# Spreading the expert weights of a two-layer mixture kernel by DMA instead of by matmul

## What was changed

The weights, transposed to 16 rows of 512 tokens by TensorE as before, but in one part instead of a high and a low one, are stored to DRAM by the SP queue. For each slot a DMA then loads one row of 2 KB on all 128 partitions, into a ring of four SBUF buffers, and VectorE reads that buffer where it read bank 3. The selection matrix, its matmul, the split of the weights and its clearing are gone. Bank 3 holds the turned keys of the first attention, and in blocks 5 and 6 every second output group. The first attention and the routing's first steps move one slot ahead. The clears of the sorted rows are issued every fourth slot instead of eight in a row, and the pathway gathers at slots 2, 3, 5 and 6 of a block.

```diff
-XS, KEYS, TURNED, MIRROR, TOP, EXP, VALS, TOTAL, ... = (-39, -36, -35, -28, -27, -26, -24, -20, ...
-UNIT, BEST, MASK, GATE_EXP, WEIGH, W_HI, SPLIT, WT = -12, -11, -10, -9, -8, -7, -6, -5
+XS, KEYS, TURNED, MIRROR, TOP, EXP, VALS, TOTAL, ... = (-40, -37, -36, -29, -28, -27, -25, -21, ...
+UNIT, BEST, MASK, GATE_EXP, WEIGH, W_TOK, WT = -12, -11, -10, -9, -8, -7, -6
...
-        return bank[4] if b >= SECOND_BANK else bank[4 + k % 2]
+        return bank[(4, 3 if b >= SECOND_BANK else 5)[k % 2]]
...
-                i = turn(bank[6][:, col(j)], kT[:, col(j)])
+                i = turn(bank[3][:, col(j)], kT[:, col(j)])
...
-        def spread(n):
-            b, k = divmod(n, E0)
...
-            if n >= 1:
-                w.wait_ge(*z_made.at(n - 1, "z"))
-            e.matmul(bank[3], sel[:, k, :], wT[b % 2], start=True, stop=True).then_inc(
-                *spread_made.up(n, "z"))
...
         def scale_input(n):
             b = n // E0
-            w.wait_ge(*spread_made.at(n, "z"))
+            w.wait_ge(w_spread[n % W_RING], 16 * (n // W_RING + 1))
...
-            e.tensor_tensor(z[n % 3], x0T[b % 3], bank[3], ALU.mult).then_inc(*z_made.up(n, "z"))
+            e.tensor_tensor(z[n % 3], x0T[b % 3], w_all[n % W_RING], ALU.mult).then_inc(*z_made.up(n, "z"))
...
+        def store_weights(b):
+            w.wait_ge(*route_act.at(b, "wT"))
+            e.dma_start(w_rows[E0 * b:E0 * (b + 1), :], wT[b % 2]).then_inc(w_stored[b % 2], 16)
+
+        def spread_weight(n):
+            b = n // E0
+            w.wait_ge(w_stored[b % 2], 16 * (b // 2 + 1))
+            if n >= W_RING:
+                w.wait_ge(*z_made.at(n - W_RING, "z"))
+            e.dma_start(w_all[n % W_RING], w_rows[n:n + 1, :].broadcast_to([P, BLK])).then_inc(w_spread[n % W_RING], 16)
...
-        for g in range(END):
+        for g in range(WT, END):
+            due(g, WT, store_weights)
+            if 0 <= g - WT < NZ0:
+                spread_weight(g - WT)
...
-            if g % 16 >= CLEAR and 8 * (g // 16) + g % 16 - CLEAR < 2 * CLEARS:
-                clear(8 * (g // 16) + g % 16 - CLEAR)
+            if g >= 0 and g % 4 == 1 and g // 4 < 2 * CLEARS:
+                clear(g // 4)
```

More of the change, by code:

```diff
@@ L36 @@
 LO = 32
+W_RING = 4
 RSQRT_SEED = 0x5F3759DF
@@ L128 @@
 XS, KEYS, TURNED, MIRROR, TOP, EXP, VALS, TOTAL, O_TURNED, OUTS, SQUARE, LOGITS = (
-    -39, -36, -35, -28, -27, -26, -24, -20, -16, -15, -14, -13)
-UNIT, BEST, MASK, GATE_EXP, WEIGH, W_HI, SPLIT, WT = -12, -11, -10, -9, -8, -7, -6, -5
-PROD = (-34, -32, -31, -30)
-SUM = (-33, -31, -30, -29)
+    -40, -37, -36, -29, -28, -27, -25, -21, -16, -15, -14, -13)
+UNIT, BEST, MASK, GATE_EXP, WEIGH, W_TOK, WT = -12, -11, -10, -9, -8, -7, -6
+PROD = (-35, -33, -32, -31)
+SUM = (-34, -32, -31, -30)
 QT, SCORES, SOFT, PT, W_OUT, VT, PV, V_SPLIT, PROJ_OUT = 16, 19, 20, 21, 22, 22, 23, 24, 25
@@ L139 @@
 AW, MLP, TABLES, PARTS = 40, 89, 98, 129
-GATHER, CLEAR, CLEARS = 3, 8, 15
+GATHER, CLEARS = (2, 3, 5, 6), 15
 TILES_AT = (150, 189)
@@ L187, in build @@
     ident, ones, iota = const[:, 0:128], const[:, 128:256], const[:, 256:272]
-    sel_raw = whole("sel_raw", [P, E0])
     x1 = whole("x1", [P, NBATCH, P])
@@ L196, in build @@
     terms = [whole(f"terms{k}", [P, P, E0 // 2 + 1]) for k in range(2)]
-    wT = [whole(f"wT{k}", [P, BLK], F32R) for k in range(2)]
+    wT = [whole(f"wT{k}", [P, BLK])[0:E0, :] for k in range(2)]
     style = whole("style", [P, 2, NBATCH])
@@ L206, in build @@
              for k, byte in enumerate((*zh_byte, *zl_byte))]
-    sel = at(R, 0, "sel", [P, E0, P], F32R)
+    w_all = several(W_RING, R, 0, "w_all", [P, BLK])
     wqkv = [at(J, 0, f"wqkv{h}", [P, E0, 3, P], F32R) for h in ("hi", "lo")]
@@ L222, in build @@
     second_way, put, less, grown = several(4, J, 0, "gate", [P, TILES, E0])
-    whl = several(2, J, 0, "whl", [P, TILES, LO + E0])
     sn = at(J, 0, "sn", [P, E0])
@@ L349, in build @@
     sorted_rows = [nc.dram_tensor(f"sorted{k}", (SORTED_ROWS, ROW), F32, kind="Internal").ap() for k in range(2)]
+    w_rows = nc.dram_tensor("w_rows", (NBLK * E0, BLK), F32, kind="Internal").ap()
     pw_rows = nc.dram_tensor("pw_rows", (NBATCH, P, 2 * P), F32, kind="Internal").ap()
     planes = nc.dram_tensor("planes", (PAD_ROWS + 2 * NTOK, P), F32, kind="Internal").ap()
-    loaded = {n: semaphore("ld_" + n) for n in ("const", "p64", "p0", "sel", "x1", "p1", "tabs", "idval", "tok",
+    loaded = {n: semaphore("ld_" + n) for n in ("const", "p64", "p0", "x1", "p1", "tabs", "idval", "tok",
                                                 "pm64", "pm32", "p2")}
@@ L357, in build @@
     w_loaded = [semaphore(f"w_loaded{k}") for k in range(len(stage))]
+    w_stored = [semaphore(f"w_stored{k}") for k in range(2)]
+    w_spread = [semaphore(f"w_spread{k}") for k in range(W_RING)]
     ff_loaded = [semaphore(f"ff_loaded{k}") for k in range(E1)]
@@ L361, in build @@
     pw_stored = [semaphore(f"pw_stored{k}") for k in range(2)]
-    pw_loaded = [semaphore(f"pw_loaded{k}") for k in range(NBLK)]
+    pw_loaded = semaphore("pw_loaded")
     rows_zeroed = [semaphore(f"rows_zeroed{k}") for k in range(2)]
@@ L371, in build @@
     setup_dve = signal("setup_dve", *numbered("style", "squares", "added", "seed", ("n", 9), "sn",
-                                              "sig", "awmax", "awless", "awinv", "aw", "sel"))
+                                              "sig", "awmax", "awless", "awinv", "aw"))
     setup_act = signal("setup_act", "tanh", "awexp")
-    zeroed = signal("zeroed", "whl0", "whl1", "wT0", "wT1", "row")
+    zeroed = signal("zeroed", "row")
     weight_hi = signal("weight_hi", "w")
@@ L388, in build @@
     outs_act = signal("outs_act", *numbered(("s", 4), ("x", 4)))
-    route_act = signal("route_act", "square", "exp", "tok", "hi", "wT")
+    route_act = signal("route_act", "square", "exp", "tok", "wT")
     route_pe = signal("route_pe", "logits", "turned")
@@ L393, in build @@
         "log", ("top", 4), "top", ("idx", 4), "gate", "none", "less", "pick0", "pick1", "first", "second", "both", "put",
-        "mask", "weigh", "sum", "inv", "w", "lo"))
-    spread_made = signal("spread_made", "z")
+        "mask", "weigh", "sum", "inv", "w"))
     z_made = signal("z_made", "z")
@@ L484, in mix_bank @@
     def mix_bank(b):
-        return bank[3] if own_mix(b) else feat_bank(b)
+        return bank[1 if b == NBLK - 5 else 3] if own_mix(b) else feat_bank(b)
     def own_mix(b):
@@ L573, in keys_turned @@
             w.wait_ge(*keys_act.at(b, "k3"))
-            if b > 3:
-                w.wait_ge(*attn_dve.at(b - 4, "lo"))
-            elif b > 0:
+            if b > 0:
                 w.wait_ge(*prod_dve.at(b - 1, "p3"))
@@ L608, in weights_turned @@
         def weights_turned(b):
-            w.wait_ge(*route_dve.at(b, "lo"))
+            w.wait_ge(*route_act.at(b, "tok"))
             for j in range(TILES):
-                i = turn(bank[7][0:LO + E0, col(j)], whl[b % 2][:, j, :])
+                i = turn(bank[7][0:E0, col(j)], w_tok[b % 3][:, j, :])
             i.then_inc(*route_pe.up(b, "turned"))
-        def spread(n):
-            b, k = divmod(n, E0)
-            w.wait_ge(*setup_dve.at(0, "sel"))
-            w.wait_ge(*route_act.at(b, "wT"))
-            if n >= 1:
-                w.wait_ge(*z_made.at(n - 1, "z"))
-            e.matmul(bank[3], sel[:, k, :], wT[b % 2], start=True, stop=True).then_inc(
-                *spread_made.up(n, "z"))
         def project_hi(n):
@@ L646, in scores @@
                 w.wait_ge(*attn_dve.at(b - 1, "lo"))
-            if b + 3 < NBLK:
-                w.wait_ge(*prod_dve.at(b + 3, "p3"))
-                w.wait_ge(*keys_act.at(b + 3, "kd1"))
             if b == NBLK - 3:
@@ L684, in project_out @@
             else:
-                one = b == SECOND_BANK and k > 0 or b == SECOND_BANK + 1 or b == NBLK - 1 and (k == 0 or not last_pairs(k))
-                n = 16 * b + k - (1 if one else 2)
+                if b == SECOND_BANK and k == 1:
+                    w.wait_ge(*prod_dve.at(NBLK - 1, "p3"))
+                    w.wait_ge(*keys_act.at(NBLK - 1, "kd1"))
+                n = 16 * b + k - (1 if b == NBLK - 1 and not last_pairs(k) else 2)
                 if n >= 0:
@@ L765, in mix_begin @@
                 w.wait_ge(*feat_dve.at(b, "g0"))
-            elif not own_mix(b - 1):
-                w.wait_ge(*z_made.at(NZ0 - 1, "z"))
+            elif b == NBLK - 5:
+                w.wait_ge(*attn_act.at(NBLK - 1, "q1"))
+            elif b == NBLK - 4:
+                w.wait_ge(*out_act.at(NBLK - 2, "e63"))
             else:
@@ L871, in tile_gate @@
                 w.wait_ge(*out_act.at(NBLK - 1, "e55"))
+            else:
+                w.wait_ge(*feat_act.at(NBLK - 5, "s3"))
             e.matmul(bank[1 + t % 2], xt[t % 2], w_ff[:, expert_of[t], 0:2 * HID], start=True, stop=True).then_inc(
@@ L916, in _ @@
                 project_lo(g)
-            if 0 <= g + 4 < NZ0:
-                spread(g + 4)
```

(51 more changed lines are left out.)

## The computation

```python
# first attention: among the 16 heads of one token, q = k = v = kx
scores = einsum('bnhd,bnjd->bnhj', q, k) / sqrt(D)
out = einsum('bnhj,bnjd->bnhd', softmax(scores), v)     # then a modulated linear map
...
# 16 experts: w are the softmax weights of the active experts, x the map's output
y = einsum('nc,ech->neh', x, p)          # for p in q_proj, k_proj, v_proj
q = einsum('ne,neh->nh', w, y)           # likewise k, v
attn = softmax(q k^T / sqrt(h))
o = attn @ v
z = einsum('ne,nh->enh', w, o)
out = einsum('enh,ehc->nc', z, o_proj)
...
x = x + first_layer(x);  x = x + second_layer(x)
```

## Baseline

| what | value |
|---|---|
| median of 3 runs (lowest to highest) | 875.29 us (874.43 to 878.42) |
| profiled execution: time, span | 878.42 us, 876.6 us |
| busy share of the span | PE 81%, DVE 72%, ACT 62%, POOL 59% |
| the scores of four successive blocks begin, in the chain that ended last | 212.14, 270.23, 328.32, 386.40 us |
| DMA over the span | 67.74 MB, mean 77 GB/s |

### Profiler output for the unedited kernel

One profiled execution on the slowest core, in us unless ns is written; L12 is line 12 of the kernel. 1 busy time (PEld: TensorE's weight loads), 2 busy tenths in 40 slices (PEclk: granted clock), 3 DMA queues, 4 the chain that ended last, 5 costly groups with the idle time before them and its releaser, 6 DMA issues.

```text
span 876.6 us, 12740 instructions
## 1 busy us (share of the span) xinstructions
PE 710.0 (81%) x3283; PEld 525.0 (60%) x3283; DVE 631.3 (72%) x1816; ACT 541.7 (62%) x1555; POOL 513.9 (59%) x473
## 2 busy tenths in 40 slices
PE   2122798999999999998999999986768887778991
PEld 1011675777777877776687677754545564455660
DVE  3797888788898888988979688775888563322432
ACT  5513344477877777776577686677776665355661
POOL 4936789795885976958654244532033555644552
PEclk9999999999999999999999999999799999788996
DMA  7500089494891911000021011150132221225325
GB/s 221 184 0 12 9 132 139 94 142 73 127 127 55 149 18 42 6 31 19 0 90 43 13 54 38 40 208 28 34 82 66 65 59 59 65 61 164 107 77 159
DMA packets 81766, 67.74 MB, mean 77 GB/s; under 512 B 6816, under 2 KB 74560, under 8 KB 81568
## 3 DMA queue, kind: packets, MB, share of 16 engines
q1 hardware_dynamic: 75616, 53.36, 31.6%
q0 software_dynamic: 6080, 13.58, 4.6%
HBM read 33.28 MB, written 33.63 MB: 76 GB/s over the span
## 4 chain that ended last, share of the span: by engine, by line
PE 46%; DVE 22%; ACT 11%; issue 9%; POOL 6%; another core or an unknown queue 3%; DMA 2%; SPq 2%; POOLq 0%; DVEq 0%; ACTq 0%
PE bank L631 6%; PE bank L632 6%; PE bank L638 5%; POOL av_l L1938 4%; PE bank L872 4%; PE bank L549 4%; ACT terms L1747 3%; PE bank L892 3%; DVE z_l L1172 2%; PE bank L620 2%; PE bank L690 2%; PE bank L692 2%; PE bank L691 2%; DVE osum_l L1053 2%
## 5 line engine op out<-in xcount | busy, mean ns | idle before, releaser
L1944 POOL TENSOR_TENSOR zl_l<-z_l,zh_l 128x512 fp32r<-128x512 f32 x128 | 165.6, 1297 | 123.7 <-ACT zh_l L1697 123.3
L1747 ACT ACTIVATE terms<-bank,w_out_l 128x128 f32<-128x128 f32 x512 | 164.5, 503 | 74.6 <-PE bank L692 63.9
L1938 POOL TENSOR_TENSOR av_l<-sc_l,kd_l 128x512 f32<-128x512 f32 x124 | 150.0, 1237 | 32.0 <-ACT sc_l L1640 29.3
L631 PE MATMUL bank<-zh_l,wqkvhi_l 128*128 128x512 f32 x384 | 155.5, 405 | 2.3 <-ACT qT_l L1706 2.3
L632 PE MATMUL bank<-zh_l,wqkvlo_l 128*128 128x512 f32 x384 | 152.8, 398 | 0.0
L1997 POOL DMA_INDIRECT planes<-res_l,dest_l x78 | 76.0, 974 | 95.0 <-ACT res_l L1864 59.4
L638 PE MATMUL bank<-zl_l,wqkvhi_l 128*128 128x512 f32 x384 | 113.0, 403 | 1.4 <-POOL zl_l L1944 1.4
L1172 DVE TENSOR_TENSOR z_l<-x0T_l,bank 128x512 f32<-128x512 f32 x128 | 87.1, 681 | 31.5 <-PE bank L620 28.8
L1697 ACT ACTIVATE zh_l<-z_l 128x512 fp32r<-128x512 f32 x128 | 85.6, 669 | 25.0 <-PE bank L638 20.3
L1501 DVE TENSOR_TENSOR hp_l<-sg_l,bank 128x256 f32<-128x256 f32 x78 | 32.7, 419 | 82.8 <-ACT sg_l L1852 51.5
L1053 DVE TENSOR_REDUCE osum_l<-av_l 128x32 f32<-128x512 f32 x128 | 82.7, 678 | 11.8 <-POOL av_l L1938 11.6
(11 more groups left out here) (289 smaller groups left out, 1540.3 us busy)
## 6 DMA issues: line engine op xcount, KB each, us to landing
sorted<-zero_row SPq DMA_DIRECT2D x30, 585.0 KB, 17.4
xs_l<-sorted SPq DMA_DIRECT2D x78, 65.0 KB
pw_rows<-pw_row_l SPq DMA_DIRECT2D x32, 128.0 KB
pw_l<-pw_rows SPq DMA_DIRECT2D x8, 512.0 KB, 3.9
parts_l<-planes SPq DMA_DIRECT2D x16, 256.0 KB
w_ff_l<-in_w_ff SPq DMA_DIRECT2D x8, 384.0 KB
xT_l<-in_xT SPq DMA_DIRECT2D x8, 256.0 KB, 7.6
x<-in_x_tok SPq DMA_DIRECT2D x1, 2048.0 KB, 10.3
```

The lines of the kernel that those rows point to most:

```text
L631: e.matmul(bank[i], wqkv[0][:, k, i, :], zh[n % RING], start=k == 0, stop=False)
L1747: e.activation(terms[four // 2][:, :, n % 8], ob[:, col(i)], ACT.Copy, bias=0.0, scale=w_out[b % 2][:, j, n:n + 1]).then_inc(*out_act.up(b ...
L1938: e.tensor_tensor(dst, p, v, ALU.mult).then_inc(*av_made.up(av_count(b, n)[0], "av"))
L1944: e.tensor_tensor(zl[n % RING], z[n % 3], zh[n % RING].bitcast(F32), ALU.subtract).then_inc(*z_split.up(n, "z"))
```

## On the chip

New time over old: 1.0275, so slower.

The changed kernel takes 898.83 us (median of 10 runs, 897.26 to 906.06) against 875.96 us for the kernel before (10 runs, 870.99 to 880.06). The ratio is estimated at 1.0275, with a 95% interval of 1.0244 to 1.0306: slower by 2.4% to 3.1%. The profiled execution has a span of 900.1 us.

What follows compares the result with a forecast made beforehand. TensorE, 58.03 of 60 us busy, was taken to set the steady loop's pace, with VectorE replacing it after the change. Sum: 875 - 6 (six blocks) - 7 (late slots) + 2 (DMA round trip) = 864 us, range 846 to 882.

Steps and rivals of the forecast that it cites:

- The gain of the removed matmul: Token-block loop: one 512-column weight-spreading matmul fewer per slot saves TensorE 0.23 us, 3.7 us a block, at most 29 us.
- The held-up multiplication: Scaled input on VectorE, both operands in SBUF while GpSimd multiplies: 0.29 us more per slot, 4.6 us a block.
- VectorE did replace TensorE as the limit: Steady blocks: VectorE rises from 51.7 to 56 us and becomes the limit; six blocks gain perhaps 1 us each, not 3.7.
- The late slots: About the last 32 slots, GpSimd's attention products finished: the full 0.23 us a slot comes back, 7 us.
- The DMA round trip: Store and reload of the weights ahead of slot 0: adds an estimated 2 us, hidden at later blocks.
- The other side named in the prediction: GpSimd's products held, z chain slips with late loads: six blocks 2 us longer each, about 882 us; slower by over 0.5%: 0.20.

## Afterwards

### Why the prediction was wrong

The main cause of the outcome: the multiplication that makes each slot's scaled input now has both operands in SBUF, and where it meets a GpSimd product, which reads SBUF too, it is held: all 67 that took longer than 0.8 us ended 0.54 to 0.56 us behind the end of a GpSimd product. Its mean went from 681 to 1285 ns, 77 us over the loop, on an engine that was already 89% busy in the steady part of the loop. A changed kernel whose scaled input is made from one SBUF operand (by a reduction over an axis of length one), with all else of the change in place, took 847.2 us; the kernel before with only that operand moved to SBUF took 913.4 us against 878.7 us. With GpSimd's attention products replaced by fills, which read nothing, the changed kernel took 842.7 us, and the multiplication's mean fell to 877 ns with both operands still in SBUF.

Point by point:

- **The gain of the removed matmul was right.** The prediction had 0.23 us per slot, 3.7 us per block of 16 slots, and called 29 us the most that the loop could give. With one SBUF operand the stretch from the first to the last slot's instruction takes 443.8 us (87.3 to 531.1) where the kernel before takes 472.5 us (88.3 to 560.8): 28.7 us less, and 31 us over the whole kernel. It isn't spread as the prediction had it. A steady block falls by 5.2 us (58.1 to 52.9), more than 3.7; the rest is TensorE's idle time, 1.97 of 60 us before and 0.30 us in that run. Part of that idle time may have gone with the matmul, ahead of which TensorE had idled 22.4 us in all for VectorE. Whether that, the new banks, the slots or the loads took the gaps away wasn't tried.
- **The held-up multiplication was foreseen, and priced far too low: this is the step that failed.** The prediction took 0.29 us more per slot in six blocks, the difference of two means: 967 ns for four first-attention products on VectorE with two SBUF operands, and 681 ns. Measured: 0.60 us more on average over 128 slots, and 0.77 us more over the 96 slots of those six blocks (138.9 us in all against 65.3, summed from the timelines), which is 12.3 us a block in place of the 4.6 in the sum. The four products were 682 ns at the shortest, 1052 at the median and 1081 at the longest; three of them ran beside GpSimd's attention products and the shortest beside none, so the mean mixed free ones with held ones. In the changed kernel the 61 multiplications below 0.8 us cost no more than before; the other 67 took (164.2 - 61 x 0.68) / 67 = 1.8 us each, 1.15 us more. GpSimd's low part, which runs in every slot, holds them as its attention products do: 33 of the 67 ended behind a low part.
- **VectorE did replace TensorE as the limit, at a dearer price.** The prediction put VectorE at 56 us of a block and let each of six blocks gain 1 us. In a steady block VectorE is 61.92 us busy of 62.84, and the block takes 4.7 us longer than before; the six blocks together take 32.4 us longer (373.4 against 341.0) where the sum had 6 us less. This is more than the whole 23 us by which the kernel is slower. ScalarE, which rounds the product, idled 93.9 us for it; the same wait was 4.6 us before. From the first to the last multiplication the loop takes 501.9 us (87.1 to 589.0), 58 us more than with one SBUF operand, so most of the 77 us of held time reached the loop's length.
- **The late slots gave less.** The prediction had 7 us back in the last 32 slots, because GpSimd's attention products are over there. They took 128.5 us in place of 131.5, and 125.9 us with one SBUF operand. Five multiplications were still held in these slots, four by a low part and the first by the last attention product (mean of the 32: 0.80 us); the prediction had not counted the low part. Why even one SBUF operand gave 5.6 us and not 7 stays open.
- **The DMA round trip cost nothing at the start.** The prediction added 2 us, a figure without a row behind it; the first multiplication began at 87.1 us, 1.2 us earlier than before. VectorE's idle time ahead of all 128 multiplications is 0.9 us, so the loads came in time.
- **The other side named in the prediction was half right.** It had GpSimd's products held up as well and the chain of VectorE, ScalarE and GpSimd slipping with late loads, 2 us per block and 882 us, and its chance for slower by over 0.5% was only 0.20. The chain did slip, by 4.7 us a steady block, and GpSimd's attention products went from 1237 to 1355 ns; but the loads weren't late, and the held multiplication on VectorE set the pace.

The Trainium skill, page "SBUF — State Buffer", section "Who interferes with whom", says that a VectorE instruction with two SBUF inputs contends with a GpSimd instruction that reads SBUF, not with one that only writes it. The runs agree on both halves: 67 of 128 multiplications were held beside GpSimd's products (59 of them for 0.9 to 1.8 us in all, 8 for longer), and when the attention products were replaced by fills, 23 of 23 that began during a fill took 0.7 us.

The granted TensorE clock isn't the main cause. It was 0.94 of the higher level, 2.4 GHz, between 100 and 460 us of the changed kernel, where TensorE had gaps, and 1.00 before; but the kernel before with the operand moved had 0.99 in that stretch and, at 913.4 us, was slower still.

### What to carry to other kernels

Before an operand of VectorE moves from PSUM to SBUF, count its SBUF operands: with two, and GpSimd busy with products that read SBUF, price the instruction at the time until GpSimd's present product ends plus most of its own (here 0.55 us from that end, 1.8 us in all for 0.68 when it was held, and over half were). Look at shortest, median and longest of such an instruction and not at a mean, and see how full VectorE is where it will run. Held time shows as busy time of the instruction, and not as a wait, so a mean that has doubled is the sign to look for.

### What was not expected of the hardware

Eight multiplications took 3.4 to 4.8 us: they were held through a run of several GpSimd operations and ended 0.55 to 0.56 us behind the last product, as in the row of 4.75 us at 236.95 (products from 237.49 to 241.14). The Trainium skill, page "SBUF — State Buffer", section "Summary: rules for kernel authors", says that the second to issue blocks until the first finishes; these eight were held past that, through three products or more. Four of the eight began while GpSimd issued a gather, but the other nine that began during a gather took 0.7 us. In the kernel before with only the operand moved, VectorE got in behind the first product nearly every time (the longest took 2.85 us, behind two products). What decides between the two wasn't tried.

GpSimd pays as well: its two kinds of large product went from 1297 to 1355 ns and from 1237 to 1355 ns on average in the changed kernel, with 34 of the 124 attention products at 1.7 us where 3 were that long before.
